# Attention on TensorE: the value products between the row scores and the second key scores of a step

**Trace summary.** How to read it: one execution, slowest core, us unless ns; L and a number is a source line. 1 busy time by engine, 2 the same in 40 slices (tenths; PEclk the granted TensorE clock), 3 DMA queues, 4 the chain that set the end, 5 groups by cost and what they waited for, 6 DMA issues and landing times. The chain is left out here.

```text
span 1162.4 us, 28245 instructions
## 1 busy us (share of the span) xinstructions
PE 1101.3 (95%) x8552; PEld 610.9 (53%) x8553; DVE 813.3 (70%) x1418; ACT 709.0 (61%) x1574; POOL 384.8 (33%) x391
## 2 busy tenths in 40 slices
PE   5999998999999999999999999999998799989997
PEld 2666663434343444344344344443342589879996
DVE  5744458787768878877877887887783276666664
ACT  2656543777567667766766766767678434534442
POOL 4644340223414424423432442441443132121121
PEclk9999997999999999999999999999999899999999
DMA  4689997687658567676595596596622676577662
GB/s 149 231 310 306 317 280 195 134 139 145 138 100 154 115 145 148 108 166 134 107 182 120 103 186 133 95 156 129 132 62 82 225 223 215 184 241 237 232 233 91
DMA packets 98408, 197.15 MB, mean 170 GB/s; under 512 B 18397, under 2 KB 59039, under 8 KB 92192
## 3 DMA queue, kind: packets, MB, share of 16 engines
q1 hardware_dynamic: 94928, 187.77, 65.7%
q0 software_dynamic: 3408, 8.46, 2.0%
HBM read 136.71 MB, written 55.13 MB: 165 GB/s over the span
## 5 line engine op out<-in xcount | busy, mean ns | idle before, releaser
L128 DVE TENSOR_REDUCE nm<-psA 128x1 f32<-128x640 f32 x500 | 493.9, 1020 | 139.8 <-PE psA L123 136.6
L1153 ACT ACTIVATE wide<-psS 128x512 f32<-128x512 f32 (+1 forms) x896 | 454.1, 574 | 171.4 <-PE psS L1199 167.1
L1199 PE MATMUL psS<-W 104*128 104x512 bf16 (+3 forms) x1024 | 304.2, 343 | 5.9 <-DMA W<-mT 2.4
L1211 PE MATMUL psO<-wide,W 128*32 128x512 f32 (+3 forms) x2048 | 225.5, 524 | 2.8 <-POOL wide L1030 2.8
L121 PE MATMUL psA<-W 96*128 96x512 bf16 x500 | 193.6, 387 | 9.6 <-DVE nm L128 6.9
L1030 POOL TENSOR_SCALAR_AFFINE_SELECT wide<-wide 128x512 f32<-128x512 f32 x128 | 78.8, 637 | 364.5 <-ACT wide L1153 364.4
L1199 PEld LDWEIGHTS psS<-W 104*128 104x128 bf16 x1024 | 86.7, 98 | 190.7 <-ACT wide L1153 131.7
L1517 ACT ACTIVATE wide<-fH,b1T 128x128 f32<-128x128 f32 x312 | 89.3, 368 | 113.6 <-PE fH L1646 109.9
L122 PE MATMUL psA<-W 96*128 96x128 bf16 x500 | 150.6, 301 | 0.0
L1646 PE MATMUL fH<-hh,W 128*128 128x128 bf16 x1872 | 120.8, 222 | 1.5 <-DVE hh L1559 1.5
L1646 PEld LDWEIGHTS fH<-hh,W 128*128 128x128 bf16 x1872 | 114.0, 100 | 5.3 <-issue 3.1
(11 more groups left out here) (201 smaller groups left out, 1115.7 us busy)
## 6 DMA issues: line engine op xcount, KB each, us to landing
W<-w_split SPq DMA_DIRECT2D x39, 1024.0 KB
W<-qk_parts SPq DMA_DIRECT2D x192, 128.0 KB, 5.1
qk_parts<-part SPq DMA_DIRECT2D x16, 1152.0 KB, 7.4
v_quads<-vs SPq DMA_DIRECT2D x8, 2048.0 KB, 9.3
W<-v_quads SPq DMA_DIRECT2D x32, 512.0 KB, 7.1
stage<-in_L_ffn_w_dram SPq DMA_DIRECT2D x32, 512.0 KB, 4.5
W<-qk_parts SPq DMA_DIRECT2D x192, 64.0 KB, 4.6
w_split<-W SPq DMA_DIRECT2D x16, 512.0 KB, 5.1
```

Source lines behind the costliest of these rows:

```text
L128: return dve.tensor_reduce(c[f"nm{q % 2}"][:, i, h:h + 1], ps[:, 0:TM + (i + 1) * P], AX.X, ALU.max, negate=True)
L1153: act.activation(pr[g % 2][:, h, 512 * k:512 * k + width(bank)], psS[cols_r.bank(kind, "exp", q, u, k)][:, 0:width(bank)], ACT.Exp).then_i ...
L1199: ins = pe.matmul(ps[:, at:at + nq], ks[q][0:SROWS + MROWS, h, kb * P:(kb + 1) * P], qs[q][0:SROWS + MROWS, h, q0:T], start=True, stop=True)
L1211: ins = pe.matmul(psO[32 * h:32 * h + 32, q0:T], vq[q][:, kb, h, :], pr[g % 2][:, h, at:at + T - q0], start=kb == 0, stop=kb == KB - 1)
```

**Old kernel.**

- median of 3 runs: 1168.12 us (1167.83 to 1171.51)
- profiled execution: 1164.12 us, span 1162.4 us
- TensorE matmuls busy: 1101.3 us, 95%
- VectorE busy: 813.3 us, 70%
- ScalarE busy: 709.0 us, 61%
- GpSimd busy: 384.8 us, 33%
- exponentials, L1153: 454.1 us in 896, mean 574 ns
- value products, L1211: 225.5 us in 2048
- key scores, L1199: 304.2 us in 1024, mean 343 ns

**Reference program.**

```python
q = x @ Wq
kv = concatenate((mem, x), axis=1) @ Wkv            # k, v
dots = einsum('bhid,bhjd->bhij', q, k) * scale      # masked where j > i + mem_len
attn = softmax(dots, axis=-1)
out = einsum('bhij,bhjd->bhid', attn, v)
x = x + tanh(g_xattn) * (out @ Wout + bout)
...                                                 # then the expert layer, one of 8 experts per token
```

**Patch.** In a step that has value products, they are issued directly behind the row score, and the second key score follows them. Before, the second key score came first. Steps 1, 5, 7, 9 and 11 of a quad get another order; steps 13 and 15 have no second key score and keep theirs, and no step with a piece of the tail is one with values. Nothing else is changed: the same instructions, buffers and waits.

```diff
                                     row_scores(psA[rows_r.bank(kind, "max", q, u)], rows_r.reused(b, kind, "max", q, u), aq, ah, i)
-                                for k in range(1, len(banks(g))):
-                                    key_scores(b, kind, q, u, k)
-                                if not first and (q, u) in TAIL_ROW:
-                                    tail_tensor(pe, c, tl, b - 1, pieces(b, kind), TAIL_ROW[q, u])
                                 if h == 1:
                                     if g == 0 and not (first and q == 0):
...
                                         wait(pe, tl.o_out, n)
                                 if g > 0 and h in (1, 3):
                                     values(n, cols_r.count(b, kind, "exp", q, 4 * g - 1, 1), q, g - 1, (h // 2,))
+                                for k in range(1, len(banks(g))):
+                                    key_scores(b, kind, q, u, k)
+                                if not first and (q, u) in TAIL_ROW:
+                                    tail_tensor(pe, c, tl, b - 1, pieces(b, kind), TAIL_ROW[q, u])
                                 if u == SHIFT_AT and not (last and q == QUADS - 1):
```

**Forecast.** It took TensorE as the limit in steps 5 to 11 and ScalarE in steps 2 to 4; only step 1 counted, 31 x 0.3 = 9 us slower, giving 1177 us, with 8 chances in 10 for 1167 to 1185.

**Effect.** The kernel now needs 1.1% more time.

The kernel takes 1181.21 us (median of 4 runs, 1181.05 to 1184.27) against 1167.97 us of the kernel before, also over 4 runs: a ratio of 1.0114 with an interval of 1.0087 to 1.0140. It is 13.2 us slower (10.2 to 16.4 us). The profiled execution took 1184.27 us, its span is 1182.5 us.

The account below looks back on a forecast made before the run.

Parts of the forecast that it names:

- ScalarE's long run begins 0.45 us later: Steps 1 to 2: second key score ready 0.38 us later, so ScalarE's run starts near 573.6 instead of 573.16.
- 0.3 us of it reach TensorE in each of 31 quads: Crossings between quads: 0.1 to 0.2 us vanishes at step 5, some 0.3 us reaches TensorE; 31 x 0.3 = 9 us.
- In steps 5 to 11 a later second key score costs next to nothing: Steps 5 to 11: TensorE is the limit, ScalarE stands 0.54 us behind the values, so only its idle time shifts.
- the same work on TensorE takes the same time in either order: Whole kernel: TensorE does the same work in either order, so only waits can move.
- The other side, 1162 us: Many steps: values fill the second key score's bank wait, 0.2 us saved per quad; faster by over 0.3%: chance 0.13.

**Why the prediction was right, and where it was not.**

A quad (four heads of one batch, 32 quads in all) is worked through in 16 steps, 0 to 15. In steps 0 to 11 TensorE makes two banks of key scores, of which ScalarE takes the exponentials; steps 1, 5, 7, 9, 11, 13 and 15 also have value products.

**The main cause.** With the value products ahead of the second key score of step 1, ScalarE runs dry: it has one exponential less in hand while the values stream, stands 0.62 us where it had stood 0.15 us, and reaches the stretch without value products (steps 2 to 4), in which it sets the pace, about 0.47 us late. TensorE pays in step 3, where it waits 0.42 us for a free bank of the three that hold key scores; the step grows by 12.1 us over all quads, of which step 5 gives 3.8 us back. With step 1 alone in the new order the kernel took 1173.96 us, 7.1 us more than before (4.4 to 9.7 us), about half of the 13.2 us of the whole change. With TensorE's new order in step 1 kept, and only ScalarE's copy of the outputs moved into its idle time, the kernel took 1168.21 us, and 1.6 us were left of the loss (-0.1 to 3.5 us). The Trainium skill, in "Perfetto Trace Analysis", section "Matmuls", has independent groups of matmuls rotate through different banks of PSUM, so that ScalarE or VectorE empties one while TensorE fills the next. The trace agrees: in the kernel before, the value products of step 1 take 0.79 us up to the next key score, ScalarE has filled banks to work on through all of it, and stands 0.15 us behind it. It also shows the limit of three banks: with one filled bank less, ScalarE stood 0.62 us.

**Slower, by a forecast of 9 us to 1177 us: right in sign, and 1181.2 us lies in the range of 1167 to 1185 us.** The forecast took the whole loss from step 1 alone. That the total came within 4 us is in part luck: step 1 cost 2 us less than its 9 us, and the steps that were put at next to nothing cost 4 to 5 us.

**ScalarE's long run begins 0.45 us later: right.** In the median quad the first exponential of step 2 starts 3.66 us after the quad's first key score instead of 3.19 us, 0.47 us later.

**0.3 us of it reach TensorE in each of 31 quads, 9 us in all: nearly.** The kernel with step 1 alone swapped was 7.1 us slower. The median quad lost 0.39, 0.28, 0.11 and 0.00 us by its place in the batch of four. That quads in which VectorE also has tail work (pieces of the layer's end for the batch before) may lose less was said, but not taken into the sum: 31 x 0.3 is right for the first two of four.

**In steps 5 to 11 a later second key score costs next to nothing, since TensorE is the limit there: wrong.** This is the step that failed, and it hid two costs. With it fell the premise that the same work on TensorE takes the same time in either order, so that only waits can move.

- Step 11: TensorE itself takes longer, and it is the limit there. With the swap in step 11 alone the kernel was 4.4 us slower (1.5 to 7.4 us). There the small matmuls of the shift (weights of 8 columns, which bring the row maxima of the next quad into place) had followed the values after 0.88 us, with a weight load that ran under them; now a key score follows, after 1.00 us, whose load does not, and there is one change between kinds of matmul more. It is 0.22 us in the median quad. With the shift put back behind the values, and only the key score behind it, step 11 has its old length and the kernel is 2.0 us slower (-0.8 to 4.9 us). The late weight load and the further change of kind were not parted by a run; the timelines put them at 0.12 and 0.1 us.
- Step 8: ScalarE is late with the second bank of step 7 and TensorE waits 0.26 us for it before step 9, 0.13 us in the median quad and 4.2 us in all in the trace. The idle time of ScalarE was not free, because the ring holds three banks and this one was needed back after only two more key scores. With steps 5, 7 and 9 alone swapped, though, the kernel took the same time as before (1168.70 us, ratio 0.9986 to 1.0019). What takes these 4 us back in the timed runs is open.

The timed parts add up to 7.1 + 4.4 + 0.2 = 11.7 us, against 13.2 us for all together, within their intervals.

**The other side, 1162 us, if the values fill waits of the second key score for a bank: did not happen.** In the trace of the kernel before, the second key score of steps 1, 5, 7, 9 and 11 found its bank free in at least 30 of the 32 quads: it started 0.06 us after the last matmul of the row score. There was no wait to fill.

**What to carry to other kernels.**

When one engine feeds another through a few buffers in program order, try to put the short producer that feeds it ahead of the long piece of work, above all just before a stretch in which the fed engine sets the pace; here two thirds of what was lost there was not made up. If the order must be the other, look for work of the fed engine that can move into its pause. And where TensorE is the limit, a reordering need not be neutral: count the handovers between kinds of matmul, and look which weight load ran hidden before.

**What the runs showed of the hardware that was not expected.**

A handover between kinds of matmul has a price that the order decides. In step 11, from the start of the same eight value matmuls, a key score followed after 1.00 us and the shift after 0.88 us; the last row matmul hands over to a key score in 0.06 us, but to the values in 0.15 us. Two handovers more in step 1, with the same work, made it 0.24 us longer.

One place of the program differs from trace to trace by more than the steps above. At the start of one quad near 319 us TensorE waits for the transfer of the row maxima that the shift has put in place (mT). Over the eight traces the wait is 0.54 to 2.02 us, and longest in the kernel before. In the two traces below TensorE comes there 0.92 us apart and goes on only 0.31 us apart, so 0.61 us of the lateness is gone. That is no rule: with steps 5, 7 and 9 alone in the new order TensorE came there 0.22 us before the kernel before, and went on 1.71 us before it. The first key score of that quad before, then with step 1 alone swapped:

```profile
319.12 0.41 PE L1199 MATMUL psS<-W 104*128 104x512 bf16 x1 [2.02 <-DMA W<-mT]
```

```profile
319.43 0.39 PE L1199 MATMUL psS<-W 104*128 104x512 bf16 x1 [1.42 <-DMA W<-mT]
```

And the granted clock differs behind that wait. The windows of the kernel before, then of the other (bounds, length, busy us of PE, PEld, DVE, ACT, POOL, then the granted clock, the DMA share and GB/s):

```profile
312.00:318.00 6.00, 4.99 (x36) 2.08 (x34) 4.84 (x8) 1.47 (x3) 1.56 (x3) 1.00 0.89 283
318.00:321.00 3.00, 1.89 (x7) 1.38 (x8) 0.80 (x1) 0.97 (x2) 2.81 (x2) 0.72 0.97 148
321.00:324.00 3.00, 3.00 (x25) 1.54 (x23) 1.23 (x3) 1.38 (x3) 0.01 (x1) 0.71 1.11 126
```

```profile
312.00:318.00 6.00, 5.90 (x42) 2.86 (x40) 4.69 (x7) 2.15 (x5) 0.84 (x2) 1.00 0.79 257
318.00:321.00 3.00, 1.58 (x12) 1.26 (x10) 1.64 (x3) 1.14 (x2) 2.81 (x3) 1.00 1.02 180
321.00:324.00 3.00, 3.00 (x30) 1.49 (x28) 2.33 (x7) 1.62 (x5) 0.68 (x1) 1.00 1.10 128
```

In the profile of the kernel before, TensorE stood 2.02 us and then had part of the stretch at 1.2 instead of 2.4 GHz (mean 0.72 and 0.71); after a wait of 1.42 us the clock stayed at its full level. The first step of that quad took 2.98 us, and 1.64 us in the profile of each of the seven other kernels, the changed one among them. A difference of one profile from the kernel before therefore looks 1.3 us too small in this place. Whether the timed executions of the kernel before have it is not seen, as only one execution was profiled.
